# Decoder kernel: the experts' last layer norm moved to GpSimd, and the second pair's silus moved behind two more decays

**Profiler page.** How to read it: one execution, slowest core, us unless ns; L and a number is a source line. 1 busy time by engine, 2 the same in 40 slices (tenths; PEclk the granted TensorE clock), 3 DMA queues, 4 the chain that set the end, 5 groups by cost and what they waited for, 6 DMA issues and landing times. The chain is left out here.

```text
span 724.7 us, 12118 instructions; the slowest of 8 cores (720.4 to 724.7 us)
## 1 busy us (share of the span) xinstructions
PE 550.3 (76%) x4027; PEld 359.9 (50%) x4027; DVE 560.9 (77%) x994; ACT 400.6 (55%) x967; POOL 393.8 (54%) x350
## 2 busy tenths in 40 slices
PE   3799966359798857877786769685675799969995
PEld 1355644225465635555554546454453466635563
DVE  2566966657675698999999999999975557857886
ACT  2567722145554756868676767664312667527552
POOL 3465423333333287888887786958623453404452
PEclk9799977669899968999999999987986899969999
DMA  7710000000000345891715342434000000000000
GB/s 175 218 46 2 2 2 1 0 29 1 2 1 1 63 172 170 240 222 34 213 38 197 62 173 66 168 60 175 0 1 18 1 2 2 2 1 1 1 16 15
DMA packets 20240, 47.02 MB, mean 65 GB/s; under 512 B 6579, under 2 KB 9476, under 8 KB 19410
## 3 DMA queue, kind: packets, MB, share of 16 engines
q1 hardware_dynamic: 20178, 46.25, 22.5%
HBM read 45.46 MB, written 0.79 MB: 64 GB/s over the span
## 5 line engine op out<-in xcount | busy, mean ns | idle before, releaser
L2048 DVE TENSOR_TENSOR_SCAN ss_state_ps<-ss_decay_ps,ss_push 128x512 f32<-128x512 f32 x128 | 150.8, 1218 | 11.6 <-ACT ss_decay_ps L1912 5.9
L2190 POOL TENSOR_TENSOR ss_push<-ss_b_all,ss_drive 128x1024 f32<-128x1024 f32 x64 | 150.6, 2355 | 9.7 <-DVE ss_drive L1618 9.0
L1912 ACT ACTIVATE ss_decay_ps<-ss_delta,ss_neg_a 128x254 f32<-128x254 f32 x256 | 107.9, 463 | 48.7 <-DVE ss_state_ps L2048 45.6
L1717 PE MATMUL ss_y_ps<-ss_folded_part,w_first_ident 128*128 128x256 f32 x128 | 46.8, 451 | 47.9 <-POOL ss_folded_part L2202 47.7
L2059 DVE TENSOR_TENSOR ss_part<-ss_state_ps,ss_c_all 128x1024 f32<-128x1024 f32 x64 | 78.3, 1224 | 2.2
L1721 PE MATMUL ss_y_ps<-ss_part,w_first_ident 128*128 128x256 f32 x256 | 74.3, 417 | 0.0
L2202 POOL TENSOR_TENSOR ss_folded_part<-ss_part 128x256 f32<-128x256 f32 x64 | 46.9, 733 | 47.0 <-DVE ss_part L2059 47.0
L1721 PEld LDWEIGHTS ss_y_ps<-ss_part,w_first_ident 128*128 128x128 f32 x256 | 54.5, 213 | 9.2
L1450 POOL TENSOR_TENSOR em_hid_low<-em_hid,em_hid_high 128x512 f16<-128x512 f32 x24 | 27.8, 1162 | 51.7 <-ACT em_hid_high L1206 51.6
L1717 PEld LDWEIGHTS ss_y_ps<-ss_folded_part,w_first_ident 128*128 128x128 f32 x128 | 21.9, 204 | 63.3 <-POOL ss_folded_part L2202 59.9
L1450 POOL TENSOR_TENSOR gm_hid_low<-gm_hid,gm_hid_high 128x512 f16<-128x512 f32 x24 | 27.8, 1162 | 42.8 <-ACT gm_hid_high L1206 42.4
(11 more groups left out here) (452 smaller groups left out, 1559.7 us busy)
## 6 DMA issues: line engine op xcount, KB each, us to landing
ss_b_all<-bc_dram SPq DMA_DIRECT2D x32, 512.0 KB, 11.0
ss_c_all<-bc_dram SPq DMA_DIRECT2D x32, 512.0 KB, 11.3
w_moe_d_gate<-d_gate SPq DMA_DIRECT2D x1, 1024.0 KB, 9.8
w_moe_d_up<-d_up SPq DMA_DIRECT2D x1, 1024.0 KB, 12.9
w_moe_d_down<-d_down SPq DMA_DIRECT2D x1, 1024.0 KB, 14.0
w_moe_e_gate<-e_gate SPq DMA_DIRECT2D x1, 1024.0 KB, 18.7
w_moe_e_up<-e_up SPq DMA_DIRECT2D x1, 1024.0 KB, 20.6
w_moe_e_down<-e_down SPq DMA_DIRECT2D x1, 1024.0 KB, 21.0
```

The costliest lines, as they stand in the source:

```text
L1717: last = nc.tensor.matmul(y_ps[:, h, 0:N], const["ident"][:], folded_part[:, (folds(g, u) - 1) % 2, :], start=False, stop=False)
L1912: last = nc.scalar.activation(seq(decay_at(n)[:, i, :]), seq(delta[:, slot, h, :]), ACT.Exp, scale=neg_a[:, h, CH * c + i:CH * c + i + 1])
L2048: nc.vector.tensor_tensor_scan(flat(state_ps[:, n % SLOTS]), flat(decay_at(n)), flat(push_all[:, n % PUSHES]), 0.0, ALU.mult, ALU.add).the ...
L2190: nc.gpsimd.tensor_tensor(push_all[:, first:first + 2], rows, drive[:, slot].unsqueeze(2).to_broadcast([128, 2, CH, N]), ALU.mult).then_in ...
```

**Starting point.**

| what | value |
|---|---|
| time, median of 3 runs | 727.42 us (727.17 to 729.13) |
| the profiled execution: time, span of its slowest core | 726.51 us, 724.7 us |
| VectorE (DVE) busy | 560.9 us, 77% |
| TensorE (PE) busy | 550.3 us, 76% |
| ScalarE (ACT) busy | 400.6 us, 55% |
| GpSimd (POOL) busy | 393.8 us, 54% |
| scans, 128 of 128x512 | 150.8 us, 1218 ns each |
| pushes, 64 of 128x1024 | 150.6 us, 2355 ns each |
| weighings, 64 of 128x1024 | 78.3 us, 1224 ns each |
| first scan, last scan start | 255.6 us, 534.8 us |

**Computes.**

```python
x = _layernorm(x + _L0_ffn_ref(x, ...))        # experts, two chosen of eight
x = _layernorm(x + _L1_attn_ref(x, ...))       # two mamba blocks, the second with a memory

def mamba_block(x, ...):
    xm, res = jnp.split(x @ in_w.T + in_b, 2, axis=-1)
    xm = silu(conv(xm) + conv_b)
    x_dbl = xm @ xp_w.T
    delta = softplus(x_dbl[..., :DT_RANK] @ dt_w.T + dt_b)
    Bm, Cm = ...                               # 16 states each
    # per step t: h = h * exp(delta_t * A) + (delta_t * u_t) * B_t ;  y_t = h . C_t
    y = (ys + xm * D_ssm) * silu(res)
    return y @ out_w.T + out_b
```

**Patch.** The experts' last norm (group 1 of the first experts; `grouped` is false there) is issued on GpSimd, behind its inverse deviation, and no longer on VectorE. ScalarE's silus of pair 1 come behind the decays of units 3 and 4 of slot 0, and no longer ahead of them. VectorE waits once for the norm's outputs ahead of slot 2.

```diff
@@ experts: vector @@
         statistics(NG - 1, 1)
         guest(STEPS * NG + 1)
-        norm(NG - 1, 1)
+        if grouped:
+            norm(NG - 1, 1)
@@ experts: gpsimd @@
         each_group(body)
         guest(STEPS * NG)
         inverse_deviation(NG - 1)
+        if not grouped:
+            pool.wait_ge(rstd_ok, NG)
+            for b in range(G):
+                nc.gpsimd.tensor_scalar(x[:, seq_range(G * (NG - 1) + b, 1), :], acc[:, 1, b:b + 1, :], mv[:, b, 0:1], rstd[:, b:b + 1],
+                                        ALU.subtract, ALU.mult).then_inc(out_ok, 1)
@@ states: scalar, body @@
             for c in range(PAIRS):
                 if more:
-                    if c == 0:
+                    if c == 0 and g > 0:
                         silus(g + 1, 1 - slot)
...
                 decays_of(g, slot, 2 * c + RING)
                 decays_of(g, slot, 2 * c + 1 + RING)
+                if c == 0 and g == 0:
+                    silus(1, 1)
                 if g + 2 < V and c == 0:
                     squares(g + 2)
@@ states: vector @@
         for g in range(V):
+            if g == 2:
+                dve.wait_ge(x_ready, B)
             body(g, g % 2)
```

**Effect.** Change in run time: +0.41%.

The changed kernel takes 731.38 us (median of 20 runs; lowest 729.86) against 727.32 us before. The ratio is 1.0041, 95% interval 1.0025 to 1.0057: slower by 0.41%, small but clear of noise. Medians are taken over all executions, ratios and intervals only over those in which no die (four cores) was held back by a lower granted clock, so a ratio can be smaller than that of the medians. The profiled execution has a span of 729.7 us on its slowest core, the same core as before (724.7 us).

What follows compares the result with a forecast made beforehand. Three engines run in lockstep where the change acts, with VectorE looking like the bound; -4.4 + 4.4 + 0.3 gave +0.3 us at most, so likeliest 727.5 us, range 725.6 to 728.9.

Steps and rivals of the forecast that it cites:

- VectorE's lead: Slot 0, behind the first two scans: without the norms VectorE gets about 4.4 us ahead, nearly all returning as waiting.
- a push and a decay: VectorE's waits in slot 0: the second push arrives near 261.2 us, and the eighth scan waits until about 274 us.
- The norms cost GpSimd 1.84 us: Slot 0, GpSimd: four norms at about 0.46 us each for 128 columns, estimated from its fold and push.
- The first fold 0.3 us later, and with it the tenth scan: Slot 0: GpSimd's first fold at 265.81 instead of 265.52 us, VectorE's tenth scan near 280.0 instead of 279.74.
- The stage behind it is the same work: Behind the stretch where the change acts: the work stays the same, so nothing is added to the sum.
- the sum of +0.3 us: Whole kernel: -4.4 us of lead, +4.4 us of waiting and +0.3 us of later fold, at most.
- A time within 0.3% of the kernel before: Whole kernel: the likeliest outcome, chance 0.77, against 0.15 for faster and 0.08 for slower by over 0.3%.
- a norm of 1 us on GpSimd: Slot 0, the way to slower: two-operation norms at 1 us each put the fold at 268.0, the end at 730 us.

**Why the prediction was wrong.**

The main cause of the slowdown, as far as it can be placed, is TensorE's clock in four slots of the state-space loop that the change doesn't touch. (The loop has eight slots of 16 scans; its first one, slot 0, holds the changed instructions.) The norms on GpSimd, put ahead of the pushes, lengthen slot 0 by 0.5 us; slot 1 then starts later against the stretches in which TensorE runs at half clock, and one lies on the sums and projections of each of slots 1 to 4. A slot hit in this way takes 34.07 us, one that is not 32.85 us. Every core had two hit slots before, and seven of the eight have four now: +2.44 us, the largest item of 4.5 us between the first scan and the end. Four runs carry this. With only the norms moved, slots 1 to 4 took 136.28 us as in the changed kernel, and the time was 731.78 us; with only the silus moved they took 133.84 us as before (727.63 us). With a delay of 1.9 us on VectorE in the kernel before, and nothing of the change, they took 136.49 us. With TensorE kept busy by extra matmuls, the changed kernel's granted clock stayed at 1.00 there and they took 131.76 us; the kernel before took 131.41 us.

That shows the cause for these slots, and not for the whole time. With the extra matmuls in both kernels, the changed one still took 6.1 us more (728.54 and 722.44 us), as the part behind the last scan differed by 3.3 us and slot 0 by 0.9.

Point by point:

- VectorE's lead doesn't survive, nearly all of it returns as waiting. Right. The 6.46 us came back as waits of 3.48, 3.04, 0.77 us and more. I had named a push and a decay as what VectorE would wait for, and they came, the decay until 275.64 us instead of 274. The longest but one, 3.04 us ahead of the third weighing, was for TensorE to free the parts: only four part buffers exist, and I had not followed VectorE that far.
- The norms cost GpSimd 1.84 us. Mis-sized: they took 3.13 us, 0.78 us for 128 columns of a subtraction and a multiplication with one scalar each per partition. I had scaled from folds and pushes, which have one operation and two inputs; a fold of 256 columns takes 0.72 us. The Trainium skill, GPSIMD Engine Reference, section Engine selection, says of one-input operations on GpSimd that they are roughly at line rate; this one, with two operations, takes 0.78 us where VectorE takes 0.34 us, and the measurement decides.
- The first fold 0.3 us later, and with it the tenth scan. The direction was right and the size not. The fold came 1.64 us later (11.57 against 9.93 us behind the first scan). TensorE took part of it back, since its clock had risen by its first projections, which took 1.08 us instead of 1.81. The tenth scan came 0.84 us later and slot 1 0.44 us on core 4, 0.49 us in the median.
- "The stage behind it is the same work", put at nothing in the sum. This is the step that failed. The instructions are the same; their durations are not. It left out 2.44 us in slots 1 to 4 and 1.40 us behind the last scan, and the sum of +0.3 us became +3.0 us by the ratio, +4.1 us by the medians. The profile before gave the hint: slots of the same work took 32.85 or 34.07 us, and the longer ones had a granted clock near 0.6 where the shorter had 1.00. I had read slot 0 alone.
- A time within 0.3% of the kernel before was called likeliest, with 8 in 100 for slower. The one way to slower that I named was a norm of 1 us on GpSimd, which would end at 730 us. It took 0.78, and that path alone gave only 0.5 us; the 731.4 us measured did not come by it.

Why the hits repeat: the clock record of core 4 in the changed kernel has half-clock stretches that begin 5.54, 5.61, 5.66 and 5.73 us into slots 1 to 4. They come 34.13 us apart and a hit slot is 34.07 us long, so after a hit the next stretch would begin 0.06 us further in. But a hit does not always bring the next one. In the six profiles without extra matmuls, a half-clock stretch that began 4.4 to 5.94 us into slot 1, 2 or 3 was followed by one in the next slot, 92 times of 92; one that began 5.97 to 6.02 us in was not, 12 times of 12. This is where the 0.5 us of slot 0 count. On core 5 the stretches of slot 0 and slot 1 begin 40.96 us apart in both kernels (259.26 and 300.22 us before, 260.44 and 301.40 us changed); slot 0 is longer, so the second one begins 5.44 us into slot 1 instead of 6.01. Before, it began 5.92 to 6.01 us in on six cores, and after one hit, on one core two, it stayed away; in the changed kernel it begins 5.19 to 5.54 us in on seven cores and all four slots are hit. Where it stayed away, slots of 32.85 us follow until it falls on one again: on core 4 of the kernel before, slot 1 has none, slot 2 has one 20.97 us in, where nothing waits for TensorE, and slots 3 and 4 have theirs 5.19 and 5.25 us in. Why the limit lies just there no run here shows. The Trainium skill, TensorE: Matmul & The Clock Gate, section What's actually happening, says that the default state is the throttled one and that activity releases it, and that the hardware's own timing does not start anew with the kernel. The traces agree with the first: in slot 0 the clock is at 0.50 behind an idle stretch of 7.55 us on TensorE before and 9.20 us after, and extra matmuls kept it at 1.00 in slots 1 to 4. The second no run here shows by itself.

What stays open: the +1.40 us behind the last scan. By the medians of the eight cores, 0.96 us of it lie between the second cross-attention's last softmax and the last experts' first activation (18.64 us, 17.68 before) and 0.36 us between the last scan and that attention's first softmax (35.71 us, 35.35 before). Over all cores and runs the first of these stretches takes longer the more of it is at half clock: about 17.1 us with 8 to 9 us at half clock, 17.7 with 11.3, 18.64 with 11.8, 22.3 with all of it. But nothing was run that holds the clock there. With only the norms moved the part behind the last scan took 190.01 us, 0.26 more than before, and it gave 3.3 us between the two kernels with extra matmuls. Nor was it tried whether the norms behind the first fold, which shorten slot 0 by 2.1 us, keep that gain when the clock is held up; as they were run, the kernel took 735.25 us.

**What to carry to other kernels.**

When two iterations of a loop with the same instructions have two distinct durations, find out what the longer one waits for before you forecast a change of a few tenths of a microsecond ahead of it: here a shift of 0.5 us was worth 2.4 us more. It is the shift that counts and not its sign: a slot 0 shorter by 2.1 us was followed by four hit slots as well. Look at more than one core, as which slots are hit differed from core to core. Judge such a change by the stretch that it acts on as well as by the total; the norms behind the first fold shortened their slot by 2.1 us and lost it again in the next four. When work moves to an idle engine, ask what stands behind it in that engine's queue and who waits for that: GpSimd was busy for only 54% of the span, and still the first fold in its queue set the slot.

**What the runs showed of the hardware.**

- A subtraction and multiplication with per-partition scalars over 128x128 f32 takes 0.78 us on GpSimd, 0.34 us on VectorE where GpSimd doesn't push, and up to 2.39 us on VectorE beside a push of 2.35 us. The Trainium skill, SBUF — State Buffer, section Who interferes with whom, says that a VectorE operation in a mode that takes both ports and a GpSimd instruction block each other for a whole instruction. The 6.46 us of the four norms beside three pushes agree with that.
- An addition of two SBUF tensors on VectorE took 1.27 us for 256 columns beside the end of a push and 0.81 us for 128 columns beside a fold, which itself took 0.91 us instead of 0.72. Neither was run alone.
- On core 4 of the changed kernel the granted clock of TensorE fell to half at 302.67 us without a long wait ahead of it: from 297.14 to 302.00 us TensorE was busy 2.17 us, and its longest wait was 1.93 us.
- Keeping TensorE busy where it waits, with matmuls whose results nobody reads, made the kernel before faster by 0.64% (ratio 0.9936, 0.9909 to 0.9962), 722.44 us.
